# Graph network on one core: destination rows by selection products in the edge stage, a node stage with added first weights and one reflection step, encoder loads four deep

**Profile.** One profiled execution on the slowest core, in us unless ns is written; L12 is line 12 of the kernel. 1 busy time (PEld: TensorE's weight loads), 2 busy tenths in 40 slices (PEclk: granted clock), 3 DMA queues, 4 the chain that ended last, 5 costly groups with the idle time before them and its releaser, 6 DMA issues. The chain is left out here.

```text
span 6505.9 us, 82830 instructions
## 1 busy us (share of the span) xinstructions
PE 4564.3 (70%) x28079; PEld 3710.7 (57%) x28079; DVE 3935.4 (60%) x10760; ACT 2700.7 (42%) x5827; POOL 2941.3 (45%) x3036
## 2 busy tenths in 40 slices
PE   0541366666666667756666777776778779999996
PEld 0431144444444457756656666665666667888885
DVE  4999533333333358821115888887888886666663
ACT  0010011111111112133335777766777766766764
POOL 1000576767676701000005666656666646555551
PEclk9555555555555578889998999888998989999997
DMA  3001811111111112222224555544554543333331
GB/s 70 1 1 45 70 11 10 10 10 10 10 10 10 10 36 66 72 82 87 85 88 130 153 157 156 155 141 137 152 156 151 156 140 99 100 99 98 99 98 42
DMA packets 439426, 523.62 MB, mean 80 GB/s; under 512 B 201897, under 2 KB 334611, under 8 KB 438803
## 3 DMA queue, kind: packets, MB, share of 16 engines
q1 hardware_dynamic: 331219, 374.11, 19.0%
q0 software_dynamic: 94976, 133.29, 10.6%
q10 hardware_dynamic: 12768, 10.44, 0.5%
HBM read 332.02 MB, written 193.16 MB: 81 GB/s over the span
## 5 line engine op out<-in xcount | busy, mean ns | idle before, releaser
L2639 POOL DMA_INDIRECT l_row<-scratch_xa,fast_rho_i x1176 | 1142.5, 972 | 1556.6 <-POOLq L133 773.4
L2735 ACT ACTIVATE l_norm<-l_pre,l_mean 128x128 f32<-128x128 f32 x2352 | 937.2, 480 | 139.2 <-DVE l_mean L2807 139.2
L2653 PE MATMUL l_psY<-l_hot,l_row 128*128 128x171 f32 (+1 forms) x3528 | 632.8, 333 | 243.0 <-DVE l_hot L2780 163.1
L2657 PE MATMUL l_psY<-l_diag,l_xt 128*128 128x128 f32 x4704 | 651.7, 297 | 211.2 <-DMA l_xt<-scratch_xa 109.2
L2653 PEld LDWEIGHTS l_psY<-l_hot,l_row 128*128 128x128 f32 x3528 | 581.3, 207 | 307.8 <-DVE l_hot L2780 180.8
L2657 PEld LDWEIGHTS l_psY<-l_diag,l_xt 128*128 128x128 f32 x4704 | 615.1, 210 | 247.9 <-issue 230.9
L2639 POOL DMA_INDIRECT l_row<-scratch_xb,fast_rho_i x588 | 588.5, 1001 | 361.9 <-issue 162.6
L2668 PE MATMUL l_psO<-k_w_conv,l_yT 128*128 128x128 f32 x4704 | 701.1, 293 | 0.0
L2120 POOL DMA_INDIRECT g_row<-scratch_rows,fast_src_i x588 | 555.9, 945 | 288.4 <-issue 153.3
L2668 PEld LDWEIGHTS l_psO<-k_w_conv,l_yT 128*128 128x128 f32 x4704 | 588.9, 197 | 143.2 <-issue 143.2
L2791 DVE TENSOR_TENSOR l_pre<-l_psO,l_xt 128x1024 f32<-128x1024 f32 x294 | 358.9, 1221 | 479.3 <-PE l_psO L2668 479.2
(11 more groups left out here) (308 smaller groups left out, 8071.6 us busy)
## 6 DMA issues: line engine op xcount, KB each, us to landing
l_xt<-scratch_xa SPq DMA_DIRECT2D x196, 512.0 KB
scratch_xa<-f_xo SPq DMA_DIRECT2D x98, 512.0 KB
scratch_xb<-l_xo SPq DMA_DIRECT2D x98, 512.0 KB
l_xt<-scratch_xb SPq DMA_DIRECT2D x98, 512.0 KB
scratch_xa<-l_xo SPq DMA_DIRECT2D x98, 512.0 KB
l_row<-scratch_xa,fast_rho_i POOLq DMA_INDIRECT x1176
scratch_rows<-q_row ACTq DMA_DIRECT2D x14, 728.0 KB
j_row<-scratch_rows SPq DMA_DIRECT2D x14, 728.0 KB
```

Of the source, the lines that this page charges most:

```text
L2639: pool.indirect_dma_start(row[h][:, b, :], None, T[old][:, :], bass.IndirectOffsetOnAxis(ap=F["rho_i"][:, s:s + 1], axis=0)).then_inc(rows ...
L2653: t.matmul(y[:, CUT[b]:CUT[b + 1]], row[k % 3][:, b, :], hot[h][:, b, 0:wide_of(b)], start=b % 3 == 0, stop=False, skip_group_check=True)
L2657: last = t.matmul(y[:, s * P:(s + 1) * P], xt[k % 3][:, s, :], diag[h][:, s, :], start=False, stop=s % 4 == 3, skip_group_check=True)
L2735: last = nc.scalar.activation(norm[h][:, s, :], pre[h][:, s, :], ACT.Identity, bias=mn[:, 1, s:s + 1], scale=mn[:, 5, s:s + 1])
```

**Starting point.**

| what | value |
|---|---|
| median of 3 runs | 6495.13 us (6484.51 to 6504.61) |
| profiled execution, own time | 6507.73 us |
| its span in the profile | 6505.9 us |
| TensorE busy | 4564.3 us (70%) |
| VectorE busy | 3935.4 us (60%) |
| GpSimd busy | 2941.3 us (45%) |
| ScalarE busy | 2700.7 us (42%) |
| mean granted TensorE clock | 0.781 |

**Task.**

```python
h = relu(layernorm(x))
# block 1, edges (s, d) = (src, dst)
def reflection(a, b): return relu(concat([a, b]) @ W1.T + b1) @ W2.T + b2
F_s = householder(reflection(h[s], h[d]))      # I - 2 v v^T / |v|^2
F_d = householder(reflection(h[d], h[s]))
L_sd  = -einsum('eki,ekj->eij', F_s, F_d)
coef  = deg[s]**-0.5 * deg[d]**-0.5            # deg counts both ends
msg_s = coef * einsum('eij,ej->ei', L_sd, h[d])
msg_d = coef * einsum('eji,ej->ei', L_sd, h[s])
x = x + relu(h - segment_sum(msg_s, s) - segment_sum(msg_d, d))
h = relu(layernorm(x))
# block 2
y = relu(h @ W_enc0 + b_enc0) @ W_enc1 + b_enc1
for _ in range(3):
    agg = segment_sum((y @ W_conv)[row] * norm, col) + b_conv
    y = layernorm(y + agg) * ln_g + ln_b
out = x + relu(y @ W_dec0 + b_dec0) @ W_dec1 + b_dec1
```

**Patch.**

1. Edge stage. Only the source rows are gathered by indirect DMA. For the destinations the 3 x 171 neighbouring nodes of each half group (18 floats a row) are loaded by two plain DMAs, 128 rows of each window into `near` and 43 into `far`; the slot's keys, turned to rows and kept in DRAM by the tables' stage, are spread over all partitions (`keyb`, 16-bit); VectorE compares them with the partition's number (`pick`, `pick_far`), and TensorE multiplies: `pick.T @ near + pick_far.T @ far`. ScalarE copies the product beside the source rows. The rows turned have 44 elements instead of 52. The compare of the destination's neighbours (`forth`) goes. `row` has six buffers instead of three, and the work of a group is spread over six turns of each engine's loop.
2. Node stage. The two first weights are added once (`w_both`), so that one product replaces two. The two reflections become one step: with d = (v.x)/|v|^2 the result is x - v d (4 - 4 |v|^2/|v|^2 guarded). Squares and the last maximum are done by ScalarE, the loads have three buffers instead of two, and a block's work on VectorE is spread over three turns of the loop.
3. Encoder. Four load buffers instead of two, and each load is issued two turns earlier.
4. The tables' stage turns the keys by five transposes and stores them; one block of zero rows is stored behind the rows.

```diff
 def phase_tables
+            pe.wait_ge(keys_ready, 1)
+            for m, (c, n) in enumerate(parts):
+                t.transpose(psK[m % 2][0:n, :], F["key"][:, c:c + n], K["ident"][:, :]).then_inc(keyT_ps, 1)
...
+                nc.scalar.activation(keyT[m % 2][0:n, :], psK[m % 2][0:n, :], ACT.Copy).then_inc(keyT_ready, 1)
...
+                sp.dma_start(T["keyrow"][c:c + n, :], keyT[m % 2][0:n, :]).then_inc(key_stored[m % 2], 16)

 def phase_meet, SyncE
+            for k in range(G):
+                h = k % 3
+                if k >= 3:
+                    sp.wait_ge(pick_ready, k - 2)
+                    sp.wait_ge(ends_ps, k - 2)
+                sp.dma_start(keyb[h][:, :], T["keyrow"][k * BK:(k + 1) * BK, :].rearrange("s p -> (s p)").partition_broadcast(P)).then_inc(keys_ready[h], 16)
+                for a in range(2):
+                    first = k * 1024 + a * 512
+                    nodes = T["rows"][first:first + 3 * 171, :].rearrange("(b q) f -> q b f", q=171)
+                    sp.dma_start(near[h][:, 3 * a:3 * a + 3, :], nodes[0:P, :, 0:FD]).then_inc(nodes_ready[h], 16)
+                    sp.dma_start(far[h][:, 3 * a:3 * a + 3, :], nodes[P:P + HI, :, 0:FD]).then_inc(nodes_ready[h], 16)
 GpSimd
                 for b in range(BK):
                     c = k * BK + b
-                    for a, name in ((0, "src_i"), (1, "dst_i")):
-                        pool.indirect_dma_start(row[h][:, b, a, :], None, T["rows"][:, :],
-                                                bass.IndirectOffsetOnAxis(ap=F[name][:, c:c + 1], axis=0)).then_inc(rows_ready[h], 16)
+                    pool.indirect_dma_start(row[h][:, b, 0:TW], None, T["rows"][:, :],
+                                            bass.IndirectOffsetOnAxis(ap=F["src_i"][:, c:c + 1], axis=0)).then_inc(rows_ready[h], 16)
 TensorE
+            def ends(k):
+                pe.wait_ge(pick_ready, k + 1)
+                pe.wait_ge(nodes_ready[k % 3], 64 * (k // 3) + 64)
+                if k >= 1:
+                    pe.wait_ge(ends_ready, k)
+                if k >= 6:
+                    pe.wait_ge(acc_ready, k - 5)
+                for b in range(BK):
+                    t.matmul(psE[:, b, :], pick[k % 2][:, b * P:(b + 1) * P], near[k % 3][:, b, :], start=True, stop=False)
+                    last = t.matmul(psE[:, b, :], pick_far[k % 2][:, b * P:(b + 1) * P], far[k % 3][:, b, :], start=False, stop=True)
+                last.then_inc(ends_ps, 1)
...
-            for k in range(G + 2):
-                transposes of k; sums(k - 1); turn(k - 2); first product of k; second product of k
+            for k in range(G + 5):
+                if 3 <= k < G + 3:
+                    second_product(k - 3)
+                if 4 <= k < G + 4:
+                    sums(k - 4)
+                if k >= 5:
+                    turn_sums(k - 5)
                 if k < G:
+                    ends(k)
                 if 1 <= k < G + 1:
+                    turn_rows(k - 1)
+                if 2 <= k < G + 2:
+                    first_product(k - 2)
 ScalarE, turn k: sumT of k - 4, acc of k - 5, then
+                    nc.scalar.activation(row[k % RR][:, :, TW:TW + FD], psE[:, :, :], ACT.Copy).then_inc(ends_ready, 1)
...
 VectorE
+            def picks(k):
+                dve.wait_ge(keys_ready[k % 3], 16 * (k // 3) + 16)
+                if k >= 2:
+                    dve.wait_ge(ends_ps, k - 1)
+                v.tensor_scalar(pick[k % 2][:, :], keyb[k % 3][:, :], F["pcol"][:, 0:1], None, ALU.is_equal)
+                v.tensor_scalar(pick_far[k % 2][:, :], keyb[k % 3][0:HI, :], F["pcol"][0:HI, 1:2], None, ALU.is_equal).then_inc(pick_ready, 1)
...
+            picks(0)
+            for k in range(G + 3):
+                if k + 1 < G:
+                    picks(k + 1)
+                if k >= 3:
+                    reflect(k - 3)
+                if 2 <= k < G + 2:
+                    weights(k - 2)

 def phase_nodes2, TensorE
                         for u in range(SLOTS // 2):
-                            t.matmul(psH[n % 2][:, u, :], K["w_self_a"][:, u, :], hT[:, g, :], start=True, stop=False)
-                            last = t.matmul(psH[n % 2][:, u, :], K["w_self_b"][:, u, :], hT[:, g, :], start=False, stop=True)
+                            last = t.matmul(psH[n % 2][:, u, :], w_both[:, u, :], hT[:, g, :], start=True, stop=True)
 ScalarE, beside its own of before
+                nc.scalar.activation(square[k % 2][:, :, :], vec[k % 2][:, :, :], ACT.Square).then_inc(squared, 1)
+                nc.scalar.activation(spread2[k % 2][:, :, :], centred[k % 2][:, :, :], ACT.Square).then_inc(spread_ready, 1)
+                nc.scalar.activation(hb[k % 2][:, :, :], scaled[k % 2][:, :, :], ACT.Relu).then_inc(ready, 1)
 VectorE
-                for n in range(2):
-                    st.link(v.tensor_tensor(prod[:, :, :], vec[:, :, :], x, ALU.mult))
-                    st.link(v.tensor_reduce(dot[:, :], prod[:, :, :], AX, ALU.add))
-                    st.link(v.scalar_tensor_tensor(dot[:, :], dot[:, :], 2.0, inv[:, :], ALU.mult, ALU.mult))
-                    st.link(v.tensor_tensor(prod[:, :, :], vec[:, :, :], spread(dot[:, :], D0), ALU.mult))
-                    st.link(v.tensor_tensor(y[:, :, :], x, prod[:, :, :], ALU.subtract))
-                    x = y[:, :, :]
+                st.link(v.tensor_tensor(prod[:, :, :], vec[h][:, :, :], x, ALU.mult))
+                st.link(v.tensor_reduce(dot[:, :], prod[:, :, :], AX, ALU.add))
+                dve.wait_ge(squared, k + 1)
+                st.link(v.tensor_reduce(less[:, :], square[h][:, :, :], AX, ALU.add))
...
+                st.link(v.tensor_tensor(less[:, :], less[:, :], inv[:, :], ALU.mult))
+                st.link(v.tensor_scalar(less[:, :], less[:, :], -4.0, 4.0, ALU.mult, ALU.add))
+                st.link(v.tensor_tensor(dot[:, :], dot[:, :], inv[:, :], ALU.mult))
+                st.link(v.tensor_tensor(dot[:, :], dot[:, :], less[:, :], ALU.mult))
+                v.tensor_tensor(prod[:, :, :], vec[h][:, :, :], spread(dot[:, :], D0), ALU.mult).then_inc(vec_done, 1)
+                st.link(v.tensor_tensor(y[:, :, :], x, prod[:, :, :], ALU.subtract))
...
+            for k in range(NB + 2):
+                if k >= 2:
+                    finish(k - 2)
+                if 1 <= k < NB + 1:
+                    reflect(k - 1)
+                    variance(k - 1)
+                if k < NB:
+                    biased(k)

 def phase_encode2, SyncE
+            def load(k):
+                if k >= 4:
+                    sp.wait_ge(hT_ps, k - 3)
+                sp.dma_start(hb[k % 4][:, :, :], group8(T["h"], k)).then_inc(loaded[k % 4], 16)
+            load(0)
+            load(1)
             for k in range(G + 2):
-                if k < G:
-                    if k >= 2:
-                        sp.wait_ge(hT_ps, k - 1)
-                    sp.dma_start(hb[k % 2][:, :, :], group8(T["h"], k)).then_inc(loaded[k % 2], 16)
+                if k + 2 < G:
+                    load(k + 2)
                 if k >= 2:
                     j = k - 2
                     sp.wait_ge(x_ready, j + 1)
                     sp.dma_start(group8(T["xa"], j), xo[j % 2][:, :, :]).then_inc(stored[j % 2], 16)
```

More of the change, by code:

```diff
@@ L1894, in phase_tables @@
         sq = sb("sq", [P, G * 8], F32)
+        keyT = [sb(f"keyT{h}", [P, P], F16) for h in range(2)]
+        psK = [ctx.enter_context(nc.psum_tensor(f"t_psK{h}", [P, P], F32)) for h in range(2)]
         psN = [ctx.enter_context(nc.psum_tensor(f"t_psN{h}", [P, 2 * 64], F32)) for h in range(2)]
@@ L1897, in phase_tables @@
         deg_ready = sem("deg_ready"); roots = sem("roots"); sq_ready = sem("sq_ready"); stored = sem("stored")
+        keys_ready = sem("keys_ready"); keyT_ps = sem("keyT_ps"); keyT_ready = sem("keyT_ready"); key_stored = [sem(f"key_stored{h}") for h in range(2)]
         block = ctx.enter_context(nc.Block())
+        parts = [(c, min(P, SL - c)) for c in range(0, SL, P)]
         @block.gpsimd
@@ L1990, in _ @@
         def _(act):
+            for m, (c, n) in enumerate(parts):
+                act.wait_ge(keyT_ps, m + 1)
+                if m >= 2:
+                    act.wait_ge(key_stored[m % 2], 16 * (m // 2))
+                nc.scalar.activation(keyT[m % 2][0:n, :], psK[m % 2][0:n, :], ACT.Copy).then_inc(keyT_ready, 1)
             for g in range(G):
@@ L1998, in _ @@
         def _(sp):
+            for m, (c, n) in enumerate(parts):
+                sp.wait_ge(keyT_ready, m + 1)
+                sp.dma_start(T["keyrow"][c:c + n, :], keyT[m % 2][0:n, :]).then_inc(key_stored[m % 2], 16)
+            for h in range(min(2, len(parts))):
+                sp.wait_ge(key_stored[h], 16 * ((len(parts) + 1 - h) // 2))
             sp.wait_ge(sq_ready, 1)
@@ L2028, in _ @@
         def _(sp):
+            sp.wait_ge(none_ready, 1)
+            sp.dma_start(T["rows"][z.NP:z.NP + P, :], none[:, :]).then_inc(none_stored, 16)
```

(147 more changed lines are left out.)

175 lines of the change are left out of this document (77 added, 98 removed).

**Estimate beforehand.** The edge stage was taken as paced by GpSimd's gathers, with TensorE's clock expected high after the change. 6495 - 600 (edge) - 150 (node) - 140 (encoder) = 5600 us, range 5440 to 5830.

**Effect.** New time over old: 2.7791, so slower.

| what | before | after |
|---|---|---|
| median | 6499.87 us | 18056.26 us (18050.24 to 18062.32, 4 runs) |
| ratio, 95% interval | | 2.7791, 2.7739 to 2.7842 |
| span of the profiled execution | 6505.9 us | 18060.6 us |
| instructions in it | 82830 | 216946 |

A forecast was written before the change was run, and what follows sets the result against it.

The forecast's parts named there:

- that only the three touched stages change the time, and all that lies behind them stays: Whole kernel: edge stage, node stage and encoder change; layers behind and tables ahead stay, but for five small transposes.
- The way named as the strongest to the slower side: Edge stage: clock stays 0.53, TensorE needs 17.5 us a group, stage 1715 us, other stages gain nothing; 6630 us; slower: 0.03.
- a gain of about 600 us was forecast: Edge stage: a group falls from 16.1 to 9.7 us, making 950 us and some 30 of filling.
- The removal: Edge stage: six of GpSimd's 12 gathers a group go, so GpSimd needs about 8 us instead of 16.1.
- the price of the twelve destination products at the low clock: Edge stage: twelve narrow products on TensorE, worth up to 5.5 us a group at clock 0.53, making 16.4 us in all.
- the expectation that a busy TensorE keeps its clock high: Edge stage: the five-deep order keeps TensorE busy and its clock high, as in the encoder (0.93); about 8.5 us at full clock.
- One wait of TensorE: Edge stage: one wait stays, as the second product comes right after ScalarE's 0.9 us on the hidden layer.
- 30 us of filling: Edge stage: some 30 us of filling on top of 950 us for the groups.
- 150 us were forecast: Node stage: a block falls from 31 to about 20 us, for a gain of 150 us.
- The mis-sized term: Node stage: half of the first product's 342 us of matmul records on TensorE goes.
- 140 us were forecast: Encoder: gain 140 us; the 271 us load wait goes, 1.4 us a group returns as a wait for ScalarE's second half.

**Why the prediction was wrong.**

The forecast was 5600 us, faster, with a range of 5440 to 5830 us. Measured were 18056 us.

**The main cause, and the step that failed: that only the three touched stages change the time, and all that lies behind them stays.** The verdict stage decides in each execution whether a second, general way through the computation has to run behind the first. The change left the gather of the destination rows out, so the test "the destination stands as often in the source's list as the source in the destination's" became "it stands there exactly once". The inputs hold one pair that joins a node with itself; its two edges have the count 2 on both sides. The old test passes them, the new one condemns them, and two edges of 150,000 send the kernel through stages that fill 11,665 us of its trace. This is shown from both sides: with the changed kernel's verdict made to accept such a pair the time was 6463.95 us, and with the strict test alone put into the kernel before it was 18132.28 us. So 11,592 of the 12,456 us between forecast and result are the general way; the other 864 lie in the three stages, most of them in the first. The description of the change has `forth` as a compare that goes, and the forecast has no term for the flag behind it. The way named as the strongest to the slower side, 6630 us, lay in the edge stage and had nothing to do with it.

**The edge stage, without the general way: a gain of about 600 us was forecast, a loss of about 160 came.** The removal was seen rightly: GpSimd's gathers fell from 1093 to 523 us and it then waited 995 us for others. So was the price of the twelve destination products at the low clock, up to 5.5 us for each group of 1,024 nodes: TensorE's busy time in the stage grew by 508 us, 5.2 for each of 98 groups. What failed is the expectation that a busy TensorE keeps its clock high. The profile before spoke against it: in the edge stage TensorE was busy for 69% of the time (1087 of 1576 us) at a clock of 0.53, in the encoder, which the forecast took as its example, for 64% (423 of 663 us) at 0.93. A group took 17.3 us, TensorE was busy for 1595 of 1691 us, and the mean granted clock stayed at 0.58 of the full rate (0.53 before). The rival that the forecast named, a low clock with 17.5 us a group and a stage of 1715 us, is what happened here. One wait of TensorE was left in each group, 0.99 us for ScalarE's hidden layer, and it was foreseen; but with TensorE's second product moved behind the destination products, so that it no longer waits, TensorE was busy for 1587 of 1591 us, the clock was 0.57 and the kernel gained 39 us. TensorE itself is the limit, at this clock: its old work of 11 us a group and 12 destination products of some 0.5 us each. What the stage would take at the full rate, and what would keep it there, no run shows. In the trace with the second product moved the granted clock was 0.50 for 3.5 us of message sums, 1.00 for 2.55 us of destination products and 0.50 again for the 4.2 us behind them, with TensorE busy throughout; the same product took 0.40 us at the one level and 0.61 at the other. The Trainium skill (TensorE: Matmul & The Clock Gate, "Part 1: The HAM clock gate") says that the clock gate's recorded events hold the half and the full rate only and nothing between; the trace agrees in these three stretches, and the stage's mean of 0.57 lies near the half rate.

Beside it the stage's first reflection comes 67 us later (809.5 against 742.2 us), where the forecast had 30 us of filling. These are SyncE's own records there and the first compare of keys on VectorE (start us, us, engine, line, operation, and in brackets the wait before it), and the time from issue to landing of the 98 loads of keys:

```profile
711.84 0.72 SPq L2145 DMA_DIRECT2D fast_self<-scratch_sq  x1
712.60 62.64 SPq L2152 DMA_DIRECT2D g_keyb<-scratch_keyrow  x1
775.29 0.43 SPq L2156 DMA_DIRECT2D g_near<-scratch_rows  x1
777.94 0.62 DVE L2290 TENSOR_SCALAR g_pick<-g_keyb,fast_pcol 128x768 f32<-128x768 f16 x1 [70.75 <-DMA g_keyb<-scratch_keyrow]
DMA to landing us min/median/max: 2.9/3.1/65.3
```

The stage's first act is to read back one number for each node in single elements. From 700 to 782 us the hardware queue moved 102,183 packets of only 0.90 MB. SyncE's record for the first load of keys, issued behind them, lasts 62.6 us, and that load landed after 65.3 us where the median is 3.1. Before, the stage loaded nothing else through that queue, and the same re-read held nothing up: GpSimd's gathers, in a queue of their own, had the first rows in within 21 us of it.

```profile
712.53 0.72 SPq L2106 DMA_DIRECT2D fast_self<-scratch_sq  x1
733.16 1.48 PE L2154 MATMUL g_psT<-k_ident,g_row 128*52 128x128 f32 x6 [171.97 <-DMA g_row<-scratch_rows,fast_dst_i]
```

**The node stage: 150 us were forecast, 48 to 65 came.** With the new node stage and encoder behind the old edge stage and verdict, the encoder's first result came 48 us earlier than before and a block of seven groups took 26 us, not 20; in the changed kernel 65 us were gained between the edge stage's last reflection and that result, some 6 of them by a shorter verdict. VectorE's work fell from 342 to 228 us, about as forecast. The mis-sized term is TensorE's time, taken from records at the clock of before: its busy time fell only from 318 to 294 us, as its clock in the stage fell from 0.80 to 0.63. The halved first product took 367 ns a record instead of about 304, and the records of the unchanged second product (`j_psV`) added up to 142 us instead of 97. With the old edge stage in front the clock was 0.60, so this is the node stage's own. And a wait was put at nothing. These groups are the first two of before, then two of after (count | busy us, mean ns | idle before):

```profile
L2377 PE MATMUL j_psV<-k_w_ref_out,j_hid 128*128 128x32 f32 x784 | 96.7, 268 | 0.0
L2413 DVE TENSOR_TENSOR j_vec<-j_psV,k_b_ref_out 128x896 f32<-128x896 f32 x14 | 15.3, 1091 | 88.5 <-PE j_psV L2377 88.5
...
L2550 DVE TENSOR_TENSOR j_vec<-j_psV,k_b_ref_out 128x896 f32<-128x896 f32 x14 | 15.3, 1092 | 112.8 <-PE j_psV L2485 112.8
L2500 ACT ACTIVATE j_spread<-j_centred 128x896 f32<-128x896 f32 x14 | 13.3, 950 | 85.3 <-DVE j_centred L2579 85.3
```

ScalarE now squares the centred values (`j_spread`) between two hidden layers. It waits 85 us for VectorE to hand them over, the hidden layer behind them is late, TensorE's second product waits 48 us for it (0 before), and VectorE in turn waits 113 us for that product (89 before). How much of the missing time is the clock and how much this ring of waits was not tried.

**The encoder: 140 us were forecast, 153 came**, by the mechanism that was named: TensorE's wait for loads fell from 271 to 28 us, and 124 us of wait for ScalarE's second half came in its place (4 before). That is a gain of some 123 us; beside it TensorE's busy time in the stage fell from 423 to 386 us, at a clock of 0.99 instead of 0.93, which the forecast did not have. So a part of the hit is luck.

With the new node stage and encoder alone, and the edge stage and verdict of before, the kernel took 6302.38 us, 0.9673 of before (0.9647 to 0.97). That is the part of the change that pays.

**What to carry to other kernels.**

Where a kernel chooses its way by a flag computed from its data, read a diff first for what it does to the flag: an operation that looks like dead weight may be the second half of a test, and the rare item that it lets pass is in the inputs. Before work is moved from one engine to another, add up the receiving engine's time at the clock that its rows of before show; a gain that needs the full clock is a bet on that clock. An operation handed to an engine with time to spare also stands in front of that engine's next work: look what it waits for. A queue that a stage used for something slow and harmless stops being harmless when the change puts loads on it that the stage waits for.

**What the runs showed of the hardware.**

With TensorE's second product moved so that it no longer waits, TensorE was busy, by the profile's records, for 99.8% of 1591 us and still had a mean granted clock of 0.57, that is, it ran mostly at 1.2 GHz. In one group of that stretch the clock was high while eight of the twelve destination products behind the message sums ran (0.40 us each, 1629 to 1631 us) and fell before the ninth, with no pause in the timeline; in the next group all twelve took 0.61 us. In the node stage, with a change that halved one product and took a third of VectorE's work away, the mean clock was 0.63 instead of 0.80, and records of an unchanged product took 340 ns instead of 268. A re-read of 102,183 packets with 0.90 MB in them delayed the next load of the same queue to 65.3 us, while the median of such loads is 3.1.
